# A decoder layer's expert stage: who copies token number and weight, how many output buffers, how often registers are read

### What is the reference?

```
x: 4096 tokens x 256, float32
x = x + retention(layernorm(x))            # 4 heads
x = x + head_attention(layernorm(x), ctx)  # 16 x 16 heads, within each token
h = layernorm(x)
probs = softmax(h @ w_gate.T)              # 16 experts
top_w, top_i = top_k(probs, 4)
for each expert e:                         # 256 -> 2 x 176 -> 256
    routed += weight[:, e] * ((silu(h @ wg[e]) * (h @ wu[e])) @ wd[e])
x = x + routed + (silu(h @ sg) * (h @ su)) @ sd
```

### What was edited?

VectorE takes over the copy of token number and weight, with the read of the expert's number that it needs, between its two other operations of a tile. GpSimd reads one register per tile in place of three. `ye` has four buffers in place of two, so ScalarE waits for the store four tiles back in place of the one two tiles back. The store itself now waits until the store two tiles back has landed, and for the other parity on a count from the table: the tile before where a tile is the first of its expert or is padding, the tile three back otherwise. TensorE reads each tile's expert number once, and keeps it for the down product.

```diff
@@ buffers
-        table = sb("table", [1, 4, NET], I32)
+        table = sb("table", [1, 3, NET], I32)
...
-        ae, aeT, ye = carve(av, ((2, INNER), (2, D), (2, D)))
+        ae, aeT, ye = carve(av, ((2, INNER), (2, D), (XB, D)))
@@ GpSimd
-            def row_meta(j, turn, b):
-                e = pl.value_load(table[0:1, 0, bass.ds(j, 1)], min_val=0, max_val=E - 1)
-                alone(pl, xe_in[b], 16 * (turn + 1))
-                alone(pl, add_done[b % 2], 16 * (2 * turn + b // 2))
-                nc.gpsimd.tensor_copy(token[b][:, :], xe[b][:, D + E:RW])
-                nc.gpsimd.tensor_copy(weight[b][:, :], xe[b][:, bass.ds(e + D, 1)]).then_inc(S["meta_out"], 1)
-
-            def add_rows(j, b):
-                for p in range(2):
-                    done = pl.value_load(table[0:1, 2 + p, bass.ds(j, 1)], min_val=16, max_val=16 * (NET // 2 + 1))
-                    alone(pl, add_done[p], done)
+            def add_rows(j, half, b):
+                landed = pl.value_load(table[0:1, 2, bass.ds(j, 1)], min_val=16, max_val=16 * (NET // 2 + 1))
+                alone(pl, add_done[(b + 1) % 2], landed)
+                alone(pl, add_done[b % 2], 16 * (half + 1))
+                alone(pl, S["meta_out"], j + 1)
                 alone(pl, S["ey_out"], j + 1)
-                pl.indirect_dma_start(out, bass.IndirectOffsetOnAxis(ap=token[b][:, :], axis=0), ye[b % 2], None,
+                pl.indirect_dma_start(out, bass.IndirectOffsetOnAxis(ap=token[b][:, :], axis=0), ye[b], None,
                                       compute_op=ALU.add).then_inc(add_done[b % 2], 16)
...
-            row_meta(0, 0, 0)
-            row_meta(1, 0, 1)
-
-            def expert_step(n, j, b, more=True):
-                if more:
-                    row_meta(j + 2, n + (b + 2) // XB, (b + 2) % XB)
-                add_rows(j, b)
-
-            groups(pl, NET // XB - 1, expert_step, XB)
-            for b in range(XB):
-                expert_step(NET // XB - 1, NET - XB + b, b, more=b < XB - 2)
+            groups(pl, NET // XB, lambda n, j, b: add_rows(j, 2 * n + b // 2, b), XB)
@@ ScalarE
-                past(act, add_done[b % 2], 16 * (half + 1))
-                nc.scalar.activation(ye[b % 2], bank[6 + b % 2][:, 0:D], ACT.Copy, scale=weight[b][:, 0:1]
+                past(act, add_done[b % 2], 16 * half)
+                nc.scalar.activation(ye[b], bank[6 + b % 2][:, 0:D], ACT.Copy, scale=weight[b][:, 0:1]
                                      ).then_inc(S["ey_out"], 1)
@@ TensorE
+                here = expert_of(GROUP * n)
+                behind = None if first else expert_of(GROUP * n - 1)
                 ahead = expert_of(GROUP * n + 1)
                 for b in range(GROUP):
                     j = GROUP * n + b
                     if not last or b + 1 < GROUP:
                         e_up(j + 1, ahead, (b + 1) % 2)
-                    if b + 1 < GROUP and (not last or b + 2 < GROUP):
-                        ahead = expert_of(j + 2)
-                    if not first or b > 0:
-                        behind = expert_of(j - 1)
+                    further = expert_of(j + 2) if b + 2 < GROUP + (not last) else None
                     if not last or b + 2 < GROUP:
                         e_turn(j + 2, GROUP // XB * n + (b + 2) // XB, (b + 2) % XB)
                     e_turn2(j, b % 2)
                     if not first or b > 0:
                         e_down(j - 1, behind, (b + 1) % 2)
+                    behind, here, ahead = here, ahead, further
@@ VectorE, table
-            for p in range(2):
-                link(v.tensor_scalar(table[0:1, 2 + p, :], before_it[:, :], float(3 - p), None, ALU.add))
-                link(v.tensor_scalar(table[0:1, 2 + p, :], table[0:1, 2 + p, :], 1, 4, ALU.arith_shift_right,
-                                     ALU.arith_shift_left))
+            link(v.tensor_tensor(past_end[:, :], before_it[:, :], tile_no[0:1, :], ALU.is_equal))
+            link(v.scalar_tensor_tensor(out=before_it[:, :], in0=past_end[:, :], scalar=2.0, in1=tile_no[0:1, :],
+                                        op0=ALU.mult, op1=ALU.add))
+            link(v.tensor_scalar(table[0:1, 2, :], before_it[:, :], 1.0, None, ALU.add))
+            link(v.tensor_scalar(table[0:1, 2, :], table[0:1, 2, :], 1, 4, ALU.arith_shift_right,
+                                 ALU.arith_shift_left))
@@ VectorE, expert stage
+            def row_meta(j, turn, half, b):
+                e = dve.value_load(table[0:1, 0, bass.ds(j, 1)], min_val=0, max_val=E - 1)
+                dve.wait_ge(xe_in[b], 16 * (turn + 1))
+                past(dve, add_done[b % 2], 16 * half)
+                past(dve, S["ey_out"], j - XB + 1)
+                v.tensor_copy(token[b][:, :], xe[b][:, D + E:RW])
+                v.tensor_copy(weight[b][:, :], xe[b][:, bass.ds(e + D, 1)]).then_inc(S["meta_out"], 1)
+
+            def expert_step(n, j, b, up=True, meta=True):
+                e_turned(j, b % 2)
+                if up:
+                    e_mul(j + 1, (b + 1) % 2)
+                if meta:
+                    row_meta(j + 2, n + (b + 2) // XB, 2 * n + (b + 2) // 2, (b + 2) % XB)
+
+            dve.wait_ge(S["tab_out"], 1)
+            row_meta(0, 0, 0, 0)
+            row_meta(1, 0, 0, 1)
             e_mul(0, 0)
-
-            def expert_step(n, j, p):
-                e_turned(j, p)
-                e_mul(j + 1, 1 - p)
-
-            groups(dve, (NET - 2) // 2, expert_step)
-            e_turned(NET - 2, 0)
-            e_mul(NET - 1, 1)
-            e_turned(NET - 1, 1)
+            groups(dve, NET // XB - 1, expert_step, XB)
+            for b in range(XB):
+                expert_step(NET // XB - 1, NET - XB + b, b, up=b < XB - 1, meta=b < XB - 2)
```

### What does the profiler show before the change?

How to read it: one execution, slowest core, us unless ns; L and a number is a source line. 1 busy time by engine, 2 the same in 40 slices (tenths; PEclk the granted TensorE clock), 3 DMA queues, 4 the chain that set the end, 5 groups by cost and what they waited for, 6 DMA issues and landing times.

```text
span 1653.5 us, 27548 instructions
## 1 busy us (share of the span) xinstructions
PE 1240.2 (75%) x5538; PEld 851.1 (51%) x5539; DVE 1026.8 (62%) x1956; ACT 635.1 (38%) x2066; POOL 962.0 (58%) x1116
## 2 busy tenths in 40 slices
PE   3677777777877787787778777556888888887883
PEld 3455555555555565455556555434555555555551
DVE  3689888889889888989888898741221212222220
ACT  2345444544444454445444544312222222222220
POOL 1456665666666666666666676543555555555553
PEclk9879877978878878879787888758998999999996
DMA  5000111101101101011011012024444444444442
GB/s 178 13 24 30 37 36 40 42 23 49 40 29 36 53 25 40 30 46 42 23 46 43 30 37 63 30 65 90 79 76 79 79 76 78 78 79 75 77 80 29
DMA packets 73687, 88.00 MB, mean 53 GB/s; under 512 B 10195, under 2 KB 64691, under 8 KB 73654
## 3 DMA queue, kind: packets, MB, share of 16 engines
q0 software_dynamic: 27168, 37.05, 13.2%
q1 hardware_dynamic: 45334, 49.45, 10.6%
q10 hardware_dynamic: 1152, 1.12, 0.2%
HBM read 41.75 MB, written 45.83 MB: 53 GB/s over the span
## 4 chain that ended last, share of the span: by engine, by line
PE 35%; issue 17%; DVE 17%; DMA 14%; POOLq 8%; ACT 5%; POOL 3%; SPq 1%; DVEq 0%; ACTq 0%
DMA out_x<-av,token 13%; POOLq L497 5%; PE bank L768 4%; PE bank L742 4%; DVE pick_row L1175 3%; PE bank L804 3%; PE bank L791 3%; ACT ret_terms L592 3%; PE bank L734 3%; PE bank L831 3%; DVE row_u L1185 3%; PE bank L805 3%; DVE attn L1074 2%; PE bank L837 2%; POOLq L487 2%
## 5 line engine op out<-in xcount | busy, mean ns | idle before, releaser
L435 POOL TENSOR_TENSOR av<-prob,kv 128x1024 f32<-128x1024 f32 x128 | 360.3, 2827 | 97.8 <-DVE attn L1074 57.1
L500 POOL DMA_INDIRECT out_x<-av,token x144 | 225.1, 1563 | 250.2 <-issue 128.0
L1289 DVE COPY av<-bank 88x256 f32<-88x256 f32 x144 | 60.6, 421 | 350.0 <-PE bank L933 350.0
L925 PE MATMUL bank<-w_gu,prod 128*128 x576 | 214.1, 496 | 47.7 <-ACT prod L683 37.2
L695 ACT ACTIVATE av<-bank,weight 128x256 f32<-128x256 f32 x144 | 68.2, 473 | 360.5 <-DMA out_x<-av,token 357.4
L925 PEld LDWEIGHTS bank<-w_gu,prod 128*128 128x128 f32 x576 | 107.0, 198 | 116.4 <-issue 84.2
L465 POOL DMA_INDIRECT expert_rows<-row,row_u x128 | 129.0, 1008 | 52.1 <-issue 44.3
L415 POOL TENSOR_TENSOR rstd<-var_eps,small 128x1 f32<-128x1 f32 x96 | 52.3, 544 | 180.1 <-DVE var_eps L1032 180.1
L1074 DVE TENSOR_REDUCE attn<-av 128x64 f32<-128x1024 f32 x128 | 154.4, 1207 | 3.8 <-POOL av L435 3.8
L1041 DVE TENSOR_TENSOR prod<-bank,kv 128x1024 f32<-128x1024 f32 x128 | 154.6, 1208 | 3.0 <-ACT kv L537 2.6
L940 PE MATMUL bank<-w_d,av 88*128 x576 | 153.6, 390 | 3.6 <-ACT av L695 3.6
(11 more groups left out here) (166 smaller groups left out, 2754.3 us busy)
## 6 DMA issues: line engine op xcount, KB each, us to landing
prod<-expert_rows SPq DMA_DIRECT2D x144, 136.5 KB, 2.1
w_gu<-in_w_gu SPq DMA_DIRECT2D x16, 352.0 KB
xin<-in_x SPq DMA_DIRECT2D x32, 128.0 KB, 2.0
ctx_t<-in_ctx_t SPq DMA_DIRECT2D x32, 128.0 KB, 2.1
out_x<-x SPq DMA_DIRECT2D x32, 128.0 KB, 1.7
expert_rows<-padding SPq DMA_DIRECT2D x24, 136.5 KB, 4.0
w_d<-in_w_d SPq DMA_DIRECT2D x16, 176.0 KB
out_x<-av,token POOLq DMA_INDIRECT x144
```

Of the source, the lines that this page charges most:

```text
L435: nc.gpsimd.tensor_tensor(o, pr.unsqueeze(2).to_broadcast([P, QH, XD, XH]), vv.unsqueeze(1).to_broadcast([P, QH, XD, XH]), ALU.mult).then_ ...
L500: pl.indirect_dma_start(out, bass.IndirectOffsetOnAxis(ap=token[b][:, :], axis=0), ye[b % 2], None, compute_op=ALU.add).then_inc(add_done[ ...
L925: last = mm(bank[2 + p][:, 0:2 * INNER], xeT[p][:, k, :], w_gu[:, bass.ds(e, 1), k, :].rearrange("p e n -> p (e n)"), start=(k == 0), stop ...
```

### How long did it take before?

| What | Before |
|---|---|
| median of the runs | 1661.16 us |
| span of the profiled execution | 1653.5 us |
| GpSimd busy, 1200 to 1400 us | 108.41 us of 200 |
| VectorE busy, 1200 to 1400 us | 41.11 us of 200 |
| ScalarE busy, 1200 to 1400 us | 56.57 us of 200 |
| TensorE busy, 1200 to 1400 us | 168.56 us of 200 |
| granted TensorE clock, 1200 to 1400 us | 0.95 |
| DMA share, 1200 to 1400 us | 0.49 |

### What happened to the run time?

The edit saved 3.8% of the run time.

The kernel after takes 1599.84 us (1594.99 to 1602.42, four runs), beside 1661.76 us for the kernel before (1658.45 to 1666.89, four runs): a ratio of 0.9623, 95% interval 0.9598 to 0.9648, 61.9 us less. The profiled execution has a span of 1597.8 us, 55.7 us less than before.

A forecast was written before the change was run, and what follows sets the result against it. TensorE was to set the pace at 3.05 us per tile instead of 3.48; over 136 tiles that saves 58 us, with a few more at expert starts about 62 us, giving 1599 us (range 1568 to 1638 us).

The forecast's parts named there:

- the sum behind it: Expert stage: 136 x (3.48 - 3.05) = 58 us, with a few us more at expert starts, about 62 us less.
- TensorE's single read: Ahead of TensorE's transposes: one register read less should halve the 27.3 us of issue time.
- GpSimd's order as a limit: Expert stage: the chain of waits goes through the store's landing (40.8%), issue time and GpSimd's queue.
- GpSimd's own time: GpSimd per tile after the change: the 1.56 us store, one read and the waits, an estimated 2.2 us.
- Four output buffers: ScalarE's order: landing taken out, so the 27.8 us in which TensorE waited for ScalarE should mostly go.
- TensorE's pace: Expert stage: TensorE sets the pace, 2.90 us of matmuls plus 0.15 us of gaps, 3.05 us per tile.
- room for the copies: VectorE in the expert stage: it has room for two small copies.
- does not bind: The store's wait for the one two tiles back: a 3.7 us landing over two tiles does not limit the pace.
- the way to a slower time: VectorE's landing wait holds up the transposes' copies: 3.8 us per tile, 46 us more, about 1707 us; slower, chance 0.06.
- Padding: Stores between 1137.9 and 1648.2 us: about eight of 144 are padding and stay on landing.
- the stalls where an expert begins: Where an expert begins: a few us more of gain, beyond the 58 us.

### Why the time came out as predicted, though the sum behind it did not hold

**The main cause.** GpSimd's serial work per tile, with the landing that it waits for, set the pace, and most of the gain came from taking one register read per tile off it. Where nothing held it up, GpSimd needed 2.97 us from store to store (43 of the 134 gaps ahead of the padding are 2.96 to 3.00 us), beside a mean of 3.48 us. About half of the difference lies at the 15 gaps where a further expert begins. With only the store's second register read taken away, the kernel took 1612.36 us: the smallest gap fell to 2.35 us and about 50 of the 62 us were there, with the same landings waited for. With GpSimd's copies and reads all put back, and the four output buffers and TensorE's single read kept, it took 1658.86 us, a ratio of 0.9984 (0.9960 to 1.0007) to the kernel before. The prediction named GpSimd's order as a limit, and that held. What moving the copies alone would bring to the kernel before was not measured, and how the 12 us beyond the one read divide among the other parts stays open.

The smallest gap alone is not the pace: 0.62 us less at each of 134 gaps would be 83 us, and the mean gap fell by 0.37 us, from 3.48 to 3.11. GpSimd's work also stands behind a landing. In the kernel before it copied for the tile two ahead only when the store two tiles back had landed, and then read and waited for its own store, as two pieces of the chain of waits show (start, duration):

```profile
1251.06 3.85 DMA out_x<-av,token
...
1257.39 0.08 POOL out_x L500
```

The landing ends at 1254.91 us and the store that follows it starts 2.48 us later, so these two tiles took 6.33 us. With the one read less the chain goes through landings for 66.9% (1200 to 1500 us), beside 43.0% before.

**GpSimd's own time.** The prediction estimated 2.2 us per tile; 1.85 us was measured. It priced the copies by their records, about 0.75 us each, and gave a read no price of its own. But with the copies and their read back on GpSimd and the store's single read kept, the smallest gap was 2.35 us, so all of that costs 0.50 us, and the time was 1606.57 us, 7 us more and at the edge of the noise. The record of a copy overlaps that of the store ahead of it; the start of one store to the start of the next shows what it costs. One register read for the store, with the change in its waits, costs 2.97 - 2.35 = 0.62 us.

**Four output buffers.** The prediction expected that most of the 27.8 us in which TensorE waited for ScalarE would go by them. The wait went, but not by the buffers, so this step failed. With two buffers put back TensorE still did not wait for ScalarE ahead of the up product, and the kernel took 1604.68 us, the same within the intervals, although ScalarE's wait for landings rose from 22.8 to 58.7 us of 300. With four buffers and GpSimd as before, TensorE waited 31.5 us of 300 for its rows instead. ScalarE's wait only passed on a delay that had its source in GpSimd.

**TensorE's single read.** The prediction expected half of the issue gap ahead of the transposes as a gain. The gap did go, to 0.0 us, but another came: where each further group of eight tiles begins, the new code reads three registers, and from 1200 to 1500 us TensorE has six gaps there of 0.8 to 2.1 us, 10.4 us in all. With the second read put back these came to 1.0 us, the gap ahead of the transposes to 10.1 us, and the kernel took 1590.16 us, not more. This step failed too.

**TensorE's pace.** The prediction took TensorE's busy time of 2.90 us per tile as fixed and added 0.15 us of gaps, 3.05 us. The sum was met, 300 us / 99 tiles = 3.03 us, but both terms were off: 2.66 us busy and 0.37 us idle, and the two errors cancelled. That part of the forecast came out by luck. The windows from 1200 to 1500 us show it (busy us of TensorE's products, its weight loads, VectorE, ScalarE and GpSimd, each with a count; granted clock, DMA share, GB/s), of the kernel before, with 87 tiles:

```profile
1200.00:1500.00 300.00, 252.32 (x1044) 162.66 (x1043) 61.94 (x174) 84.61 (x261) 163.07 (x261) 0.96 0.49 78
```

of the kernel after, with 99 tiles:

```profile
1200.00:1500.00 300.00, 263.49 (x1178) 191.42 (x1177) 90.31 (x395) 107.87 (x295) 154.06 (x100) 0.97 0.56 89
```

and of the kernel after with eight buffers for token number and weight, with 110 tiles:

```profile
1200.00:1500.00 300.00, 279.80 (x1320) 206.76 (x1318) 105.64 (x440) 115.72 (x330) 168.62 (x110) 1.00 0.60 99
```

The same products hold 2.90, 2.66 and 2.54 us of a tile, 12% less from the first to the last, where the granted clock rises by 4% (0.96, 0.97 and 1.00); the weight loads hold 1.87, 1.93 and 1.88 us. So the busy time of the products was no fixed need of a tile. What stretches their records is not shown: with TensorE's second read put back they hold 2.71 us at a granted clock of 1.00, more than in the kernel after, although TensorE is idle less. The Trainium skill says in "Trainium Kernel Development and Optimization", section Performance Expectations, that matmul busy time is a bad measure of how close a kernel is to its limit, because matmuls are pipelined, and that the busy share of weight loads is a good one; by these three rows the trace agrees: for 26% more tiles the share of the weight loads rose from 54 to 69%, and that of the products only from 84 to 93%.

**VectorE.** The prediction said that VectorE has room for the copies, and that the store's own wait for the landing two tiles back does not bind; it had VectorE's wait for a landing only as the way to a slower time. The store's wait indeed came to 7.7 us of 300. The copies are short (0.15 us each), but the token buffer is free only when the store four tiles earlier has landed, and VectorE waits for that in its order, ahead of the next tile's copy and product: 171.1 us of 300. With eight buffers in place of four the kernel took 1559.50 us, 40 us less, and TensorE's wait for VectorE ahead of its second transposes went from 14.1 to 0.0 us. That kernel also has longer loops on three engines, whose share was not measured. So the change moved part of a wait from GpSimd to VectorE, where it still cost time; TensorE did not set the pace alone, as the prediction had it.

**Padding and the start of an expert.** About eight of the 144 tiles were to stay on landings; nine gaps did, 44.3 us before and 43.8 us after. A few us more were to come from the stalls where an expert begins. This term failed: these 15 gaps took 77.3 us in both kernels, and nearly the whole gain lies in the other 119, which shrank from 3.27 to 2.81 us.

### What carries over to other kernels?

Measure what an engine in order needs per turn by the smallest distance between two of its recurring instructions where it waits for nobody: register reads show in no busy time, and records that overlap show too much. When several parts of a change act on the same engine, taking one back alone can cost little while taking all back costs everything; add one part alone to the kernel before as well. When a copy moves to another engine, its waits move along, so give its buffers enough depth that the wait is met before the engine comes to it.

### What did the runs show of the hardware?

A register read for the store on GpSimd, with the change in its waits, cost 0.62 us of its serial time, more than two 128x1 copies and their read together (0.50 us). The copies' records are about 0.75 us each on GpSimd and 0.154 us on VectorE.

A store's record on GpSimd is 1.55 us in the kernel after (1.56 before), and its rows land some 3.7 to 3.9 us after its start in most pieces of the chain, before and after, although the DMA share rose from 0.49 to 0.56. The Trainium skill's "Perfetto Trace Analysis", section "DMA Instruction — SWDGE (GPSIMD)", says that such a record ends when the descriptors are written and not when the data has moved; the trace agrees, with 1.55 us beside the landing.
